# Depthwise stores issued from ScalarE's DMA queue instead of SyncE's

## The edit

The function `store_out` moves from SyncE's program to ScalarE's. It is called after the first copy of the next chunk, and once after the last step. Its wait, its addresses and its semaphore are the same. The loads, and the small stores of the statistics, stay in SyncE's queue.

```diff
@@ def sync(sp) @@
-        def store_out(n, s):
-
-            sp.wait_ge(cv_free, n * CC + CC)
-            dst = dw_d[bass.ds(n * CC, CC)].rearrange("c g b q -> (g b) c q")
-            sp.dma_start(dst, Oc[s]).then_inc(o_stored[s], 16)
...
                 load_scale(n + 1, 1 - s)
-            if not is_step(n, 0):
-                store_out(n - 1, 1 - s)
...
-        store_out(CHUNKS - 1, 1)
@@ def scalar(act, prepare_high) @@
+        def store_out(n, s):
+
+            act.wait_ge(cv_free, n * CC + CC)
+            dst = dw_d[bass.ds(n * CC, CC)].rearrange("c g b q -> (g b) c q")
+            act.dma_start(dst, Oc[s]).then_inc(o_stored[s], 16)
...
                 take_conv(n, m, s, c)
+                if n > 0 and c == 0:
+
+                    store_out(n - 1, 1 - s)
...
         run(act, step)
+        store_out(CHUNKS - 1, 1)
```

## The program it belongs to

```python
def _L0_conv_ref(x, w3, ..., w1, ..., dw7, dwk, ...):
    rep = _silu(_bn(_conv(x, w3, 1), g1, b1, m1, v1) + _bn(_conv(x, w1, 0), g2, b2, m2, v2))
    y = rep + _conv(x, dw7, 3, groups=DIM) + _conv(x, dwk, K // 2, groups=DIM)
    return _silu(_bn(y, g3, b3, m3, v3))

x = x + _L0_conv_ref(_gn(x), ...)
```

## The kernel as it stood

| | before |
|---|---|
| time, median of 3 (lowest to highest) | 1695.99 us (1692.07 to 1696.06) |
| the profiled execution: its own time, its span | 1693.8 us, 1692.0 us |
| TensorE (PE) busy in the span | 1632.8 us, 96% |
| VectorE (DVE) busy | 1519.6 us, 90% |
| ScalarE (ACT) busy | 885.7 us, 52% |
| granted TensorE clock, of full speed | 0.995 |
| stores of `depthwise_out`: count, KB each, us to landing | 32, 1568.0, 15.7 |
| DMA traffic from 60 to 560 us | 134.87 MB, mean 270 GB/s |

### One profiled run, no edit

The page is one execution under the profiler, slowest core; times in us unless marked ns, Lnnn a source line. Parts: engine busy times, 40 slices in busy tenths (PEclk is TensorE's granted clock), DMA queues, the critical chain, the costliest instruction groups (busy, mean ns, idle before and its releaser), DMA issues.

```text
span 1692.0 us, 31549 instructions
## 1 busy us (share of the span) xinstructions
PE 1632.8 (96%) x13193; PEld 1132.7 (67%) x13193; DVE 1519.6 (90%) x2429; ACT 885.7 (52%) x958; POOL 175.1 (10%) x177
## 2 busy tenths in 40 slices
PE   4999999999988999999999999999999999999997
PEld 4998999999985555555555555555555555555554
DVE  6887887899989999999999999999999999999994
ACT  3666876677775444444444444444444444444432
POOL 1333332335320000000000000000000000000000
PEclk9999999999999999999999999999999999999999
DMA  9999999999855455454455454455454455455433
GB/s 227 264 298 284 291 295 297 301 300 297 237 187 206 154 188 212 158 189 176 154 186 212 161 186 179 154 182 213 164 183 182 154 179 209 171 180 185 154 141 126
DMA packets 133312, 347.67 MB, mean 205 GB/s; under 512 B 24730, under 2 KB 91314, under 8 KB 133170
## 3 DMA queue, kind: packets, MB, share of 16 engines
q1 hardware_dynamic: 133170, 345.67, 62.4%
HBM read 242.60 MB, written 103.04 MB: 204 GB/s over the span
## 4 chain that ended last, share of the span: by engine, by line
PE 87%; DMA 7%; DVE 4%; ACT 1%; issue 1%; SPq 0%; DVEq 0%; ACTq 0%
PE pair L1177 34%; PE bank L1177 34%; PE bank L547 10%; PE pair L525 7%; DMA depthwise_out<-high 6%; DVE high L772 1%; ACT high L622 1%; DMA low<-in_x 1%; DVE bn L727 0%; DVE high L1314 0%; PE bank L502 0%; ACT low L670 0%; PE bank L507 0%; SPq L385 0%; DVE low L910 0%
## 5 line engine op out<-in xcount | busy, mean ns | idle before, releaser
L1177 PE MATMUL pair<-high,low 128*128 128x392 f16 x3456 | 591.1, 331 | 3.6 <-DVE high L1314 3.6
L1177 PE MATMUL bank<-high,low 128*128 128x392 f16 x3456 | 588.8, 331 | 2.1 <-ACT high L631 2.1
L1177 PEld LDWEIGHTS pair<-high,low 128*128 128x128 f16 x3456 | 336.8, 97 | 250.3 <-issue 6.9
L1177 PEld LDWEIGHTS bank<-high,low 128*128 128x128 f16 x3456 | 336.1, 97 | 246.8 <-issue 2.2
L547 PE MATMUL bank<-high 120*128 120x168 f16 (+3 forms) x4608 | 307.0, 220 | 13.7 <-issue 6.0
L547 PEld LDWEIGHTS bank<-high 120*128 120x128 f16 (+1 forms) x4608 | 301.2, 98 | 17.8 <-issue 6.3
L1227 ACT ACTIVATE high<-high,bias,scale 128x1568 f32<-128x1568 f32 x63 | 106.8, 1695 | 388.8 <-DVE high L1358 388.8
L772 DVE TENSOR_TENSOR high<-pair,high 120x1024 f16<-120x1024 f32 x192 | 234.1, 1219 | 47.9 <-ACT high L622 47.1
L622 ACT CAST high<-pair 120x1024 f16<-120x1024 f32 x192 | 194.0, 1011 | 94.6 <-PE pair L525 94.5
L525 PE MATMUL pair<-perm,mid 128*120 128x128 f32 (+1 forms) x1536 | 210.0, 281 | 14.7 <-DVE high L772 11.7
L1192 ACT CAST high<-high 128x1218 f16<-128x1218 f32 x128 | 154.6, 1207 | 87.9 <-DVE high L1307 51.6
(11 more groups left out here) (121 smaller groups left out, 1063.7 us busy)
## 6 DMA issues: line engine op xcount, KB each, us to landing
low<-in_x SPq DMA_DIRECT2D x64, 784.0 KB, 16.1
depthwise_out<-high SPq DMA_DIRECT2D x32, 1568.0 KB, 15.7
high<-depthwise_out SPq DMA_DIRECT2D x64, 784.0 KB, 7.4
high<-in_x SPq DMA_DIRECT2D x64, 784.0 KB, 8.9
out<-high SPq DMA_DIRECT2D x63, 784.0 KB, 4.3
high<-band_vectors SPq DMA_DIRECT2D x64, 450.0 KB, 10.3
low<-in_x SPq DMA_DIRECT2D x16, 1624.0 KB, 7.8
mid<-in_x SPq DMA_DIRECT2D x16, 1624.0 KB, 7.8
```

The source lines that it names most:

```text
L1177: last = nc.tensor.matmul(acc, wt[k][:, zw, ci, dx, c * P:(c + 1) * P], U[h][:, zx, ci, k, :, dx:dx + W], start=(n == 0), stop=(n == 9 * C ...
```

## A guess before measuring

The prediction took TensorE and the DMA engines, both nearly full in the depthwise stage, as the bound. From 1696 us it took off 9.2 us of waits and added 2 us for issuing: 1689 us, range 1679 to 1706.

## Timing with the edit

New time over old: 1.0274, so slower.

The changed kernel takes 1745.44 us (median of 4 runs, 1739.76 to 1746.57). The kernel before took 1696.03 us (median of 4 as well), so the medians are 49 us apart. The ratio over all runs is 1.0274, 95% interval 1.0232 to 1.0316, which is clear of no change. The profiled execution of the changed kernel has a span of 1744.8 us against 1692.0 us, and all of this difference of 52.8 us lies in the depthwise stage.

What follows compares the result with a forecast made beforehand.

Steps and rivals of the forecast that it cites:

- TensorE and the DMA engines are both nearly full, and the one wait that counts is the copy's for the older store: Depthwise stage: a chunk's first convolution copy waits for the store two chunks back, on ScalarE 12 times, 20.1 us in all.
- The store is issued about 4 us later: Depthwise stage: the store's issue moves from 308.62 us to behind the copy that ends near 312.8 us.
- In its own queue a store takes 11 us, even if the loads go first: Store in ScalarE's queue: 1.4 MB of loads left plus its own 1.6 MB at 270 GB/s, landing near 324 us.
- So the wait vanishes, worth 9.2 us: Depthwise stage: the store lands before it is waited for, saving the 9.2 us that TensorE's matmuls waited for VectorE copies.
- The issue on ScalarE costs 2 us: ScalarE issues 32 stores at 0.43 us, 14 us, mostly hidden in its waits for transposes; 2 us charged.
- The way to the slower side: Depthwise stage: each store issued only after the one before lands; at 15 us latency the time is 1720 us; slower: chance 0.24.
- The dense stage is as before: Dense stage: the change was claimed to leave it as it was.

## Review

### Why the prediction was wrong

The main cause, as shown: the new place of the store closes a loop. ScalarE issues the store of a chunk only behind its first copy of the next chunk, and that copy waits until the older store has landed. One store is in flight at a time, and a chunk can't take less than one store's latency, 16.1 us in the median, where it took 14.9 us before. In the chain of work that ended last, stores make up 71.3% from 60 to 570 us, with up to nine end to end, against 19.3% before the change. With the store issued just ahead of that copy, in the same queue, the loss fell from 49 us (1745.4 us) to 24 us (1716.5 us against 1692.2 us); with SyncE's queue kept and only the place moved, it was 66 us (1757.7 us against 1691.9 us). The separate queue has a cost of its own: with the loop opened, 22 us (store issued at its chunk's end) and 24 us (just ahead of the copy) are still lost, and a store issued in ScalarE's queue at the end of its chunk takes 18.1 us against 15.9 us in SyncE's queue. The two losses don't add up to that of the changed kernel: the late place alone lost 66 us, the separate queue alone 22 us, both together 49 us. In the closed loop a store took about as long in either queue, 16.1 and 16.2 us.

Point by point:

- "TensorE and the DMA engines are both nearly full, and the one wait that counts is the copy's for the older store": right. It is the wait that grew, from 20.1 to 76.7 us.
- "The store is issued about 4 us later": somewhat short. It followed the chunk's band load by 6.3 us (309.11 to 315.42, and 6.3 us is also the median from 60 to 460 us, with 2.4 to 10.4 us in single chunks), where before it was 1.3 us (307.33 to 308.62). The 4 us were read from a chunk of the old kernel; the new wait delays the issue that hangs on it.
- "In its own queue a store takes 11 us, even if the loads go first": this step failed. It took 16.1 us in the median. The rate was right: 270 GB/s was assumed, and 272 GB/s moved during the store of 315.42. The work beside it was not. For the loads 1.4 MB was counted, and 3.02 MB moved while the store was in flight: 1.93 MB up to 324.5 us, and 1.09 MB behind that, mostly of the next chunk. The next chunk's bands were issued at 325.48 us, 16.4 us behind those of this chunk, so a store issued 6 us into the chunk had some 10 us before they competed with it. The 4 us before its issue also didn't go to loads alone, as the 1.4 MB assume: the older store landed only at 315.4 us, and a load of 384 KB of weights stood beside bands and x. In the one queue of before the next loads stood behind the store; in two queues they pass it. Up to 324.5 us the store got 0.43 of 2.38 MB, 18%. Even the 1.93 MB and its own 1.61 MB would have taken 13 us at 270 GB/s.
- "So the wait vanishes, worth 9.2 us": this hung on the 11 us and fell with it. The premise can be met: with the x loads of the later chunks cut to an eighth the store landed in 10.8 us, and TensorE was then busy for all of 60 to 260 us.
- "The issue on ScalarE costs 2 us": in that same kernel, which issues all 32 stores from ScalarE, TensorE loses nothing visible in those 200 us. The term is nearer to zero.
- The way to the slower side was named with the right mechanism (each store issued only after the one before has landed), but with 15 us of latency and a chance of 0.24, where 16.1 us and the outcome belonged to it. Its own terms were also added wrongly: 15, 0.6 and 0.4 us make 16.0 us, which is 1.1 us over 14.9 us and not 0.8, and over 30 chunks 1729 us and not 1720. And the 0.6 us of copy don't belong in it, since the store is issued at the copy's start (315.42 and 315.41 us). The period measured was 16.6 us, 1.7 us over that of before.
- "The dense stage is as before": right. Its first long run of matmuls in the chain begins at 524.9 us before and at 578.5 us after, 53.6 us later, and the spans differ by 52.8 us.

The Trainium skill, DMA: Bandwidth & Descriptors, in Issuing engines are not separate DMA queues, says that DMAs started by different engines run on the same 16 DMA engines and interleave, and that issuing from several saves only sequencer time. The trace agrees as far as it goes: x and band loads land in 13.0 and 7.3 us instead of 16.1 and 10.6 us, stores no sooner than before (16.1 and 15.9 us), and total traffic went down, not up, from 291 to 261 GB/s. The same page of the Trainium skill, in Queues, rings and completion order, says that each engine takes turns between the queues that have work, a packet of about 9 to 17 descriptors at a time. The trace doesn't show these turns: each piece of a store that it counts is 1568 bytes, and from 315.4 to 324.5 us there were 275 of them beside 642 pieces of loads, 290 of these under 512 bytes and 352 of 2 KB or more. So the store had 30% of the pieces and 18% of the bytes. No run here changed the size of the pieces alone, so the reason for this share is open.

### What to carry to other kernels

Before a DMA's issue is moved into another engine's program, follow what that engine waits for ahead of it: if one of those waits is for an earlier DMA of the same kind, the double buffer works as a single one, and the period can't be less than the latency. On DMA engines that are busy all the time (1.02 from 60 to 160 us here) a queue of its own takes nothing from the work; it reorders it, here in favour of loads that had time and against the store that had none. And when a latency is estimated from the bytes ahead of a transfer, count the bytes that will be issued while it is in flight, not only those that are there.

### What was not expected of the hardware

- One 1568 KB store took from 5.8 to 22.3 us in the changed kernel, and from 5.8 to 22.5 us in the kernel before. The DMA engines' share of busy time didn't tell how well they worked: from 60 to 160 us it was 1.02 both before and after, at 296 and 258 GB/s.
- The time that an issue takes seems to show what stands ahead of it in its queue. Two x loads directly behind a store took SyncE 8.02 us to issue before the change (294.96 us), 1.31 us with the store in ScalarE's queue (310.54 us), and 1.20 us with the store in SyncE's queue but issued after the x loads (318.98 us). The time saved gained nothing, since SyncE then waited for the end of the chunk ahead of its band loads: from 60 to 560 us 343.7 us in all. Before it waited there for 131.6 us and for another 129.4 us ahead of its x loads.
